# The transpose of the hidden codes moved from a DMA queue to TensorE

### What is the reference?

```python
def bit_linear(x, w, b):
    gamma_x = jnp.clip(jnp.max(jnp.abs(x), axis=-1, keepdims=True), 1e-05, None)
    scale_x = 127.0 / gamma_x
    x_dq = jnp.clip(jnp.round(x * scale_x), -128.0, 127.0) / scale_x
    gamma_w = jnp.clip(jnp.mean(jnp.abs(w)), 1e-05, None)
    w_dq = jnp.clip(jnp.round(w / gamma_w), -1.0, 1.0) * gamma_w
    return jnp.einsum('bsd,hd->bsh', x_dq, w_dq) + b
...
x = x + jnp.tanh(g_xattn[0]) * _L0_xattn_ref(_layernorm(x), ctx_2048, mask, ...)
h = _layernorm(x)
gate = jax.nn.silu(bit_linear(h, gate_w, gate_b))
val = bit_linear(h, val_w, val_b)
x = x + jnp.tanh(g_ffn[0]) * bit_linear(gate * val, out_w, out_b)
```

### Which lines change?

The DMA transpose, its two target buffers and the f16 buffer of codes are gone. TensorE transposes the codes in two halves of eight 128x128 blocks, straight from the low halves of the rounded f32 words, into psO, the first half behind chunk 1 of the stage's gate and value products and the second behind chunk 2. ScalarE copies each half from psO into a single buffer and takes off the constant there. The second half is written to psO only when the first has been copied. The silu that overwrites a tile of hidden values now waits for the transposes that read it.

```diff
-        hidT = [r.bitcast(F16).rearrange("p (k n) -> p k n", k=FC) for r in (room(2)[:, 0:2 * D], room(3)[:, 2 * D:])]
-        hid16 = room(2)[:, 2 * D:].bitcast(F16)
+        hidT = room(2)[:, 0:2 * D].bitcast(F16).rearrange("p (k n) -> p k n", k=FC)
...
-            def hidden_T(row, t):
-
-                last, u = ahead(row, t, -2)
-                wait_alone(sp, s_met_sp, o_done, last, u + 1)
-                for h in range(2):
-                    wait_alone(sp, s_met_sp, h16_ready, row, 2 * t + h + 1)
-                    sp.dma_start_transpose(hidT[t % 2][:, h * FC // 2:(h + 1) * FC // 2, :],
-                                           hid16[:, h * F // 2:(h + 1) * F // 2]).then_inc(hidT_loaded.sem, 16)
...
                 def silu(t, n):
 
+                    if n == 0:
+                        last, u = ahead(b, t, -2)
+                        wait(act, hid_tr, last, 2 * u + 2)
...
-                def hidden_codes(row, t, h):
-
-                    cols = slice(h * F // 2, (h + 1) * F // 2)
-                    if h == 0:
-                        last, u = ahead(row, t, -1)
-                        wait(act, hidT_loaded, last, 16 * 2 * (u + 1))
-                    if ffn and not prev and (t, h) == (0, 0):
-                        act.wait_ge(s_wtr, 2 * W_GROUPS + 4)
-                    wait(act, hq_ready, row, 2 * t + h + 1)
-                    A.activation(hid16[:, cols], gs[:, t % 2, cols], ACT.Identity,
-                                 bias=round_c[:, 2:3]).then_inc(h16_ready.sem, 1)
+                def hidden_T(row, t, h):
+                    wait(act, hid_tr, row, 2 * t + h + 1)
+                    A.activation(hidT[:, h * FC // 2:(h + 1) * FC // 2, :].rearrange("p k n -> p (k n)"),
+                                 half(psO), ACT.Identity, bias=round_c[:, 1:2]).then_inc(hidT_ready.sem, 1)
...
-                        if down and n in (CODES_AT, CODES_AT + 1):
-                            hidden_codes(*last, n - CODES_AT)
+                        if down and n in (1, 2):
+                            hidden_T(*last, n - 1)
...
+                def hidden_transpose(row, t, h):
+
+                    codes = low(gs[:, t % 2, :])
+                    wait(pe, hq_ready, row, 2 * t + h + 1)
+                    if h == 0:
+                        last, u = ahead(row, t, -1)
+                        wait(pe, ys_ready, last, u + 1)
+                    else:
+                        wait(pe, hidT_ready, row, 2 * t + 1)
+                    for i in range(FC // 2):
+                        k = h * FC // 2 + i
+                        ins = M.transpose(half(psO)[:, i * P:(i + 1) * P], codes[:, k * P:(k + 1) * P], eye16[:])
+                    ins.then_inc(hid_tr.sem, 1)
+
                 def down(row, t, chunks):
 
                     if 0 in chunks:
-                        last, u = ahead(row, t, -1)
-                        wait(pe, ys_ready, last, u + 1)
-                        wait(pe, hidT_loaded, row, 16 * 2 * (t + 1))
+                        wait(pe, hidT_ready, row, 2 * t + 2)
                     for k in chunks:
-                        ins = M.matmul(psO[:], hidT[t % 2][:, k, :], wo2[:, k, :], start=(k == 0), stop=(k == FC - 1))
+                        ins = M.matmul(psO[:], hidT[:, k, :], wo2[:, k, :], start=(k == 0), stop=(k == FC - 1))
...
+                        if finish and i in (1, 2):
+                            hidden_transpose(*last, i - 1)
```

More of the change, by code:

```diff
@@ L213, in build @@
         deq = sb("deq", [P, 3])
-        round_c = sb("round_c", [P, 3])
+        round_c = sb("round_c", [P, 2])
         minus_half = sb("minus_half", [P, 1])
@@ L338, in build @@
         hq_ready = per_row("hidden_rounded", NT * 2)
-        h16_ready = per_row("hidden_codes_ready", NT * 2)
-        hidT_loaded = per_row("hidT_loaded", 16 * NT * 2)
+        hid_tr = per_row("hidden_transposed", NT * 2)
+        hidT_ready = per_row("hidT_ready", NT * 2)
         o_done = per_row("out_product", NT)
@@ L468, in body @@
                         load_w(2, W_CHUNKS - 1)
-                    if prev if t == 0 else ffn:
-                        hidden_T(*ahead(b, t, -1))
                     if prev if t < 2 else ffn:
@@ L908, in _ @@
             V.memset(round_c[:, 0:1], ROUND)
-            V.memset(round_c[:, 2:3], -ROUND)
             then(V.memset(round_c[:, 1:2], -HALF))
@@ L1653 @@
 N_TABLES = 11
-CODES_AT = 0
 FIRST = -1
```

### Where does the old version spend its time?

The page is one execution under the profiler, slowest core; times in us unless marked ns, Lnnn a source line. Parts: engine busy times, 40 slices in busy tenths (PEclk is TensorE's granted clock), DMA queues, the critical chain, the costliest instruction groups (busy, mean ns, idle before and its releaser), DMA issues.

```text
span 830.0 us, 13672 instructions
## 1 busy us (share of the span) xinstructions
PE 720.4 (87%) x4319; PEld 356.2 (43%) x4374; DVE 697.0 (84%) x1413; ACT 532.4 (64%) x693; POOL 241.1 (29%) x427
## 2 busy tenths in 40 slices
PE   4695657979999999999999899989999899988983
PEld 4442344434444454445444544454445444443431
DVE  6778877898889988898889988998899879879880
ACT  3447859858557855794579458855786557744652
POOL 4101003212233324242423333324331343134321
PEclk9898778989999999999999999999999999999998
DMA  8571345120232313222322232223322222222132
GB/s 278 192 267 62 112 188 156 30 52 14 64 71 65 76 53 83 63 63 63 82 63 63 63 82 63 63 63 73 73 63 63 58 50 64 30 74 51 39 77 51
DMA packets 119243, 67.64 MB, mean 81 GB/s; under 512 B 98460, under 2 KB 98460, under 8 KB 118440
## 3 DMA queue, kind: packets, MB, share of 16 engines
q1 hardware_dynamic: 119208, 67.20, 30.3%
HBM read 39.91 MB, written 10.50 MB: 61 GB/s over the span
## 4 chain that ended last, share of the span: by engine, by line
PE 40%; DVE 34%; issue 13%; ACT 10%; POOL 1%; DMA 1%; DVEq 0%; POOLq 0%; another core or an unknown queue 0%; ACTq 0%; SPq 0%
PE psum L1449 13%; PE psum L1416 12%; PE psum L1440 6%; DVE psum L1000 4%; DVE arena L1005 4%; ACT arena L765 2%; DVE arena L1105 2%; DVE hmax L1009 2%; DVE xmax L1077 2%; PE psum L1395 2%; DVE stats L1065 1%; DVE arena L1094 1%; DVE arena L1113 1%; PE psum L1475 1%; DVE delta L1050 1%
## 5 line engine op out<-in xcount | busy, mean ns | idle before, releaser
L1416 PE MATMUL psum<-ternary,xqT 128*128 128x512 f16 x1024 | 257.4, 381 | 9.3 <-DVE arena L1005 5.8
L566 POOL TENSOR_TENSOR rstd<-var_e,minus_half 128x1 f32<-128x1 f32 x64 | 40.1, 626 | 392.4 <-DVE var_e L1045 244.6
L1416 PEld LDWEIGHTS psum<-ternary,xqT 128*128 128x128 f16 x1024 | 98.6, 98 | 125.0 <-DVE arena L1005 11.3
L1440 PE MATMUL psum<-ternary,arena 128*128 128x512 f16 x512 | 127.9, 383 | 13.3 <-DMA arena<-arena 12.9
L1000 DVE SCALAR_TENSOR_TENSOR psum<-psum,dequant,valb_b 128x512 f32<-128x512 f32 x128 | 96.3, 752 | 20.7 <-PE psum L1416 20.2
L1005 DVE TENSOR_TENSOR arena<-psum,arena 128x512 f32<-128x512 f32 x128 | 88.5, 691 | 24.3 <-ACT arena L702 20.4
L702 ACT ACTIVATE arena<-psum,dequant 128x512 f32<-128x512 f32 x128 | 86.1, 677 | 26.7 <-PE psum L1419 14.0
L1449 PE MATMUL psum<-wo_hi,arena 128*128 128x512 f16 x256 | 84.6, 393 | 2.5 <-DVE arena L1113 1.9
L1449 PE MATMUL psum<-arena,wq_hi 128*128 128x512 f16 x256 | 77.6, 385 | 7.1 <-ACT arena L756 7.1
L710 ACT ACTIVATE arena<-arena,round_c,hscale 128x1024 f32<-128x1024 f32 x64 | 75.9, 1236 | 4.6 <-DVE hscale L1021 4.4
L1440 PEld LDWEIGHTS psum<-ternary,arena 128*128 128x128 f16 x512 | 49.0, 99 | 69.1 <-issue 18.2
(11 more groups left out here) (180 smaller groups left out, 1271.9 us busy)
## 6 DMA issues: line engine op xcount, KB each, us to landing
arena<-in_x SPq DMA_DIRECT2D x64, 256.0 KB, 2.8
out<-arena SPq DMA_DIRECT2D x32, 256.0 KB, 2.1
arena<-in_L_ffn_gate_w SPq DMA_DIRECT2D x4, 1024.0 KB, 10.9
arena<-in_L_ffn_out_w SPq DMA_DIRECT2D x3, 1024.0 KB, 9.4
ternary<-in_L_ffn_val_w SPq DMA_DIRECT2D x2, 1024.0 KB, 10.5
kcur<-k_scratch SPq DMA_DIRECT2D x64, 32.0 KB, 2.2
ternary<-in_ctx SPq DMA_DIRECT2D x1, 1024.0 KB, 5.3
ternary<-in_L_xattn_Wk SPq DMA_DIRECT2D x1, 1024.0 KB, 8.0
```

Of the source, the lines that this page charges most:

```text
L1416: ins = M.matmul(ps[:], xqT[:, t % 2, k, :], w[:, k, cols], start=(k == 0), stop=(w is wv and k == KC - 1))
L1440: ins = M.matmul(psO[:], hidT[t % 2][:, k, :], wo2[:, k, :], start=(k == 0), stop=(k == FC - 1))
```

### What were the times without the change?

| | |
|---|---|
| time, median of 3 runs | 832.51 us (832.0 to 833.04) |
| the profiled execution | 832.0 us, span 830.0 us |
| TensorE busy | 720.4 us (87%) |
| VectorE busy | 697.0 us (84%) |
| ScalarE busy | 532.4 us (64%) |
| GpSimd busy | 241.1 us (29%) |
| chain that ended last | PE 40%, DVE 34%, issue 13%, ACT 10%, DMA 1% |
| DMA packets | 119243, of them 98460 under 512 B |
| TensorE's waits for the transposed codes | 12.9 us in 5 waits, the longest 8.7 us |

### What was predicted before the run?

The prediction took TensorE to set the pace in the middle of the kernel, with room in some stages. It added 17 us there and took 5 us back for the transport: 832.5 + 17 - 5 = 844.5 us, range 837 to 855.

### Did it help?

Slower: a run takes 1.0% more time than it did.

The changed kernel takes 839.84 us (median of 4 runs, 838.97 to 841.25) against 832.25 us for the kernel before (median of 4, 831.23 to 833.04): a ratio of 1.010, 95% interval 1.0087 to 1.0112. It is 7.6 us slower. Over 23 executions of the changed kernel (838.48 to 842.28) the median is 840.64 us, and over the 19 of the kernel before that ran beside the experiments it is 832.27, a difference of 8.4. The profiled executions differ by more, spans of 839.7 and 830.0 us, so the traces have 9.7 us to explain.

A forecast was written before the change was run, and what follows sets the result against it.

The forecast's parts named there:

- Price of a transpose: TensorE's stream: 57 ns each, 0.92 us per tile, about 1.0 us with two switches, at most 32 us in all.
- Where it lands: Four stages of a row: 1.0, 0.8, 0.3 and 0.2 us added, 2.3 us a row, about 17 us.
- the number of rows: Middle of the kernel: the added 2.3 us a row was counted over 7.5 rows.
- the share put on the third and fourth stage: Later stages of a row: 0.3 us added in the third, 0.2 in the fourth, where TensorE already waits for VectorE.
- What the end gives back: Transport that goes away: last down product starts about 2.6 us sooner, other waits give 1 us; 5 us taken back.
- other waits: Waits for the transfer other than the one before the last down product: 1 us given back.
- The speculative part: Last down product: perhaps a higher clock, as it took 5.17 us for 16 matmuls where 8 take 1.89 elsewhere.
- The handshake: Each half's eviction, 1.1 us, fits under roughly 1.9 us of gate and value products; little waiting of TensorE expected.
- The other side: Most stages: VectorE waits set the pace, 3 of 32 us visible, end gives 6 us; 829.5 us; chance of faster 0.07.

### Why the prediction held, and where its sizes were off

**The main cause.** The changed kernel is slower because the 16 transposes per tile lengthen TensorE's own stream in the two of a row's four stages in which it had 0.1 to 0.2 us of idle time. Sixteen transposes of 55 ns are 0.88 us per tile. In the traces, from a stage's mark (the transpose of the inverse scales, made once a stage) to the next, the first stage of a full row grew from 25.12 to 26.01 us and the second from 19.38 to 20.28; the third grew by 0.1 to 0.3, and the fourth by nothing except in one row (0.3). From the end of the first row to the last stage this makes 12.0 us, of it 10.8 in the first two stages, and 3.5 us came back at the end of the kernel. Added alone to the kernel before, with the DMA transpose kept, the transposes cost 10.6 us (842.87 against 832.27). With one transpose in place of eight in each half, in the first two stages of a row alone, the changed kernel fell from 839.8 to 832.4 us; with the same done in the last two stages it stayed at 840.0.

**Price of a transpose.** The prediction took 57 ns from a group of four and 1.0 us per tile with two switches back to long matmuls. Measured: 55 ns, 0.89 us per tile, and no cost of switching that shows. The Trainium skill, in "TensorE: Matmul & The Clock Gate", Part 4 (PE-mode transpose), gives about 275 ns for a 128x128 transpose within a kernel. The trace shows a duration of 219 ns but a start every 55 ns, and it is the second number that the stream pays. The granted clock stayed at 1.00 in the stages of full rows, with all 16 transposes among the matmuls of each.

**Where it lands.** The forecast was 1.0, 0.8, 0.3 and 0.2 us for the four stages, 2.3 a row over 7.5 rows, 17 us. Measured: 0.9, 0.9, 0.1 to 0.3 and 0 in all rows but one, about 2.0 a row on average, and 12.0 us in all. Two terms of this sum were too large. Of the 5 us too much, about 3.4 are the number of rows, for which the prediction gave no reason: the pattern holds for six. The first row starts without a tile to transpose (the first transpose starts at 179 us) and its later stages grow by nothing; in the last row, without attention of a later row, the stages have waits that take the transposes up (its three stages before the last mark sum to -0.1 us). The rest, 0.3 us a row, is the share put on the third and fourth stage. The prediction read its stages from stretches at 327 to 350 and 375 to 396 us that run over a stage's end; from mark to mark TensorE had 2.7 us of idle time in the third stage and 1.95 in the fourth. The fourth absorbs its transposes, since 0.92 us of waiting for VectorE stood just where they were put; with seven of each eight left out there, that wait was back at 0.81 us.

**What the end gives back.** Forecast: 5 us, of it 2.6 us at the last tile and 1 us from other waits, which leaves about 1.4 us for a perhaps higher clock. Measured in the profiled run: 2.3 us at the last tile and 1.2 us at the one before it, and nothing from the clock: the last down product took 5.22 us after 5.17 before. The speculative part was the wrong one. TensorE still waits 4.7 us in three pieces around the last transposes, and is granted 1.2 GHz for part of the product. So the cost in the middle was forecast 5 us too high and the gain at the end 1.5 us too high, and the two errors cancel in part.

**The handshake.** TensorE writes the second half to psO only when ScalarE has evicted the first, and the prediction expected little waiting from it. In full rows it was right: the eviction (1.11 us) fits under 1.9 us of products. With one transpose in place of eight in every half but all waits and evictions kept, the kernel took 832.3 us. The new order of evictions and waits is not quite free: the third stages of the six rows grew by 1.1 us in sum, and by 0.3 with the transposes alone added to the kernel before, so some 0.8 us of the 12.0 belong to it. A second limit is close: with most transposes of the first two stages left out, TensorE waits 0.27 us for an exponential of ScalarE, which the longer stream otherwise hides, and the second stage comes no nearer than 0.3 us to its old length. At the last tile no products stand between the halves, and there the waits for the evictions show, 1.60 and 1.21 us.

**The other side.** The strongest way to a faster kernel was that waits for VectorE pace most stages, which would have given 829.5 us. That holds for the fourth stage and nearly for the third, and not for the first two. The Trainium skill, in "VectorE: DVE Perf Modes", advises TensorE for a 128x128 transpose wherever a PSUM destination will do (Rules for kernel authors), and prices the two ways at 390 and 1309 ns for bf16 (The three transpose paths). The trace agrees in the order: eight blocks take TensorE 0.61 us, and the DMA transpose of eight landed 3.1 us after its issue (median). But the slower transfer cost TensorE 12.9 us of waiting in the whole kernel, 11.3 of them after 790 us, and the faster transposes cost 12 us in its middle and won back only 3.5 at its end, so here the advice did not pay.

**What stays open.** The profiled executions lie 9.7 us apart, where the medians differ by 7.6 (by 8.4 over 23 and 19 executions). About 1.3 us of the 9.7 come from the first row. Before any of the added transposes had started, TensorE ran at 1.2 GHz for part of 140 to 144 us, and this stage took 1.7 us longer than before. The kernel before ran at 1.2 GHz for part of 164 to 168 us, and its next stage was 0.4 us longer than in the changed kernel. The lines give the stretch, its length, the busy time of TensorE, its weight loads, VectorE, ScalarE and GpSimd, then the granted clock, the DMA share and GB/s. The changed kernel:

```profile
140.00:144.00 4.00, 4.00 (x13) 1.50 (x11) 0.53 (x2) 2.79 (x4) 1.18 (x1) 0.57 0.81 224
164.00:168.00 4.00, 2.65 (x19) 1.48 (x20) 3.97 (x5) 2.38 (x4) 0.00 (x0) 1.00 0.30 66
```

The kernel before, same stretches:

```profile
140.00:144.00 4.00, 3.95 (x19) 1.85 (x19) 2.15 (x6) 3.51 (x5) 1.57 (x4) 1.00 0.84 234
164.00:168.00 4.00, 4.00 (x18) 1.70 (x16) 3.89 (x8) 0.91 (x2) 0.00 (x0) 0.58 0.00 0
```

In these two traces TensorE had been busy 1.84 of the 4 us before 140. All four traces of kernels without the DMA transpose show the early fall, and the two of kernels with it don't. The four profiled executions with the fall took 0.3 to 1.0 us more than the median of their kernel, and the two without it 0.3 to 0.7 us less. That would fit a fall that comes in some executions only; without the 1.3 us the traces would lie 8.4 us apart. Whether it is chance or follows from the change isn't shown.

### What carries over to other kernels?

Price work that is moved to an engine by the room in each stage, not by its mean busy share: TensorE was 87% busy, yet two of four stages had 0.1 to 0.2 us of idle time, and there the added 0.9 us showed in full, while in the other two it vanished. A transfer that takes microseconds but is issued early enough cost nothing in the full rows; it is worth replacing where it is exposed, here on the last two tiles. A kernel that transposes only those on TensorE was not run; the 3.5 us that the end gave back are an estimate of what it could gain. Count the stages in which a pattern holds: here the first and the last of eight rows had neither the work nor the limits of the middle. And read a stage from mark to mark, since a stretch that runs over its end mixes two limits.

### What did the runs show of the hardware?

- Eight pipelined f16 transposes of 128x128 start 55 to 56 ns apart, each lasting 219 ns, at a granted clock of 1.00, and cost nothing more that shows between 512-column matmuls (0.89 us for 16, in the first two stages of all full rows).
- The DMA transpose of a tile's 128x2048 f16 codes, beside a full stream of TensorE, made no difference to the length of its stages (26.01 and 20.27 us with it, 26.01 and 20.28 without).
- An eviction by ScalarE of 128x1024 f16 from PSUM took 1114 ns, about as long as a conversion of the same number of f32 from SBUF (1143 ns).
- After 6 to 9 us at the end in which TensorE had at most 16 transposes to do, the last 16 matmuls took 5.1 to 5.4 us in four kernels and 6.4 us in the two where fewer transposes came in the first stages of the rows. In the first four the granted clock rose from 0.50 to 1.00 within the product (mean 0.69 over it before and after the change), in the other two only at its last matmuls. Two shorter kernels lost 1.2 us of their gain in this way. Why the clock rose later there, these runs don't show.
